# Gates and value spread of the last two tiles on ScalarE, key and value weights split apart, constant products in groups of four, and a new order of the stages

**Profile.** How to read it: one execution, slowest core, us unless ns; L and a number is a source line. 1 busy time by engine, 2 the same in 40 slices (tenths; PEclk the granted TensorE clock), 3 DMA queues, 4 the chain that set the end, 5 groups by cost and what they waited for, 6 DMA issues and landing times.

```text
span 370.4 us, 11920 instructions
## 1 busy us (share of the span) xinstructions
PE 339.8 (92%) x4240; PEld 270.2 (73%) x4240; DVE 288.0 (78%) x857; ACT 247.9 (67%) x636; POOL 236.3 (64%) x393
## 2 busy tenths in 40 slices
PE   7787768999999999999999999999999998889785
PEld 5565456887778787887787887887877886577564
DVE  1357688899988988788888887898789788856643
ACT  1369667897988875977688768866975793251322
POOL 2240758465378567876688859866786576684480
PEclk9589699999999999999999999999999999999999
DMA  6583265752110210030012112000010001000000
GB/s 192 154 287 86 64 124 159 147 93 85 33 37 16 76 50 10 16 81 24 25 36 59 41 35 80 7 19 3 9 44 18 3 2 31 2 0 18 0 2 29
DMA packets 33337, 20.32 MB, mean 55 GB/s; under 512 B 12704, under 2 KB 32384, under 8 KB 33280
## 3 DMA queue, kind: packets, MB, share of 16 engines
q1 hardware_dynamic: 32832, 19.18, 19.6%
q10 hardware_dynamic: 448, 0.39, 0.4%
HBM read 18.47 MB, written 1.10 MB: 53 GB/s over the span
## 4 chain that ended last, share of the span: by engine, by line
PE 61%; POOL 15%; DVE 10%; issue 6%; ACT 3%; DMA 2%; SPq 1%; DVEq 0%; POOLq 0%; ACTq 0%
PE p_pt L559 6%; PE p_s L544 4%; PE p_r L781 2%; PE p_ct L504 2%; PE p_r L637 2%; PE p_r L587 2%; PE p_o L576 2%; PE p_s L546 2%; PE p_s L545 2%; PE p_kv L528 2%; PE p_kv L516 2%; PE p_r L606 2%; POOL c L1868 1%; POOL w_t L1936 1%; PE p_o L578 1%
## 5 line engine op out<-in xcount | busy, mean ns | idle before, releaser
L1077 ACT ACTIVATE prob_raw<-sm,neg_max 128x257 f32<-128x257 f32 x128 | 64.5, 505 | 3.6 <-DVE neg_max L1379 3.4
L1379 DVE CUSTOM_DVE_ANT_0 sm<-p_s,mask_b 128x257 f32<-128x257 f32 x128 | 51.8, 419 | 10.8 <-PE p_s L546 8.3
L1356 DVE SCALAR_TENSOR_TENSOR p_lo<-p_pt,p_hi 128x512 f16<-128x512 f32 x64 | 43.9, 686 | 5.0 <-ACT p_hi L1043 4.8
L1043 ACT ACTIVATE p_hi<-p_pt 128x512 f16<-128x512 f32 x64 | 37.9, 592 | 14.1 <-PE p_pt L559 13.9
L559 PE MATMUL p_pt<-ident,prob_raw 128*128 128x128 f32 x256 | 40.0, 279 | 2.4 <-DVE p_lo L1356 1.9
L1868 POOL TENSOR_TENSOR c<-ctx_s,c 128x384 f16<-128x384 f32 x32 | 29.8, 930 | 17.1 <-ACT c L1043 17.0
L559 PEld LDWEIGHTS p_pt<-ident,prob_raw 128*128 128x128 f32 x256 | 27.8, 141 | 6.3 <-issue 3.9
L1401 DVE COPY o_raw<-p_o 32x64 f32<-32x64 f32 x128 | 27.4, 214 | 5.2 <-PE p_o L578 2.1
L576 PE MATMUL p_o<-v_s,p_hi 128*128 128x64 f16 x256 | 29.2, 194 | 1.3 <-DVE p_lo L1356 1.3
L1043 ACT ACTIVATE c_t<-p_ct 128x768 f16<-128x768 f16 x32 | 25.8, 805 | 5.9 <-PE p_ct L504 5.8
L578 PE MATMUL p_o<-v_s,p_lo 128*128 128x64 f16 x256 | 29.1, 194 | 0.0
(11 more groups left out here) (304 smaller groups left out, 1200.1 us busy)
## 6 DMA issues: line engine op xcount, KB each, us to landing
ctx_s<-in_ctx SPq DMA_DIRECT2D x32, 192.0 KB, 2.6
mask_b<-mask_dram SPq DMA_DIRECT2D x32, 64.2 KB, 3.1
w_n<-in_w SPq DMA_DIRECT2D x2, 1024.0 KB, 8.4
qkvff_n<-in_qkvff SPq DMA_DIRECT2D x1, 1280.0 KB, 6.8
xq<-in_x SPq DMA_DIRECT2D x8, 128.0 KB, 2.0
xr<-in_x SPq DMA_DIRECT2D x8, 128.0 KB, 2.7
out<-qkvff_n SPq DMA_DIRECT2D x8, 128.0 KB, 2.5
vl<-vl_dram SPq DMA_DIRECT2D x4, 224.0 KB, 6.1
```

Source lines behind the costliest of these rows:

```text
L1043: return nc.scalar.activation(o, i, ACT.Copy, scale=scale)
L1077: nc.scalar.activation(prob[:, par, g, :], sm[:, g, :], ACT.Exp, bias=neg_max[:, g:g + 1], scale=-1.0, accum_out=sums[:, b, g:g + 1]).then ...
L1356: return v.scalar_tensor_tensor(out=o, in0=x, scalar=scale, in1=high, op0=ALU.mult, op1=ALU.subtract)
L1379: v.tensor_tensor_reduce(sm[:, g, :], p_s[half][:, 0:M], mask_b[:, b, :], -(HD ** -0.5), HUGE, ALU.add, ALU.min, neg_max[:, g:g + 1]).then ...
```

**Starting point.**

| what | value |
|---|---|
| time, median of 3 runs | 372.52 us (372.05 to 373.54) |
| the profiled execution's own time | 373.25 us |
| its span in the trace | 370.4 us |
| TensorE busy | 339.8 us (92%) |
| VectorE busy | 288.0 us (78%) |
| ScalarE busy | 247.9 us (67%) |
| GpSimd busy | 236.3 us (64%) |

**Reference program.**

```python
def block(x, context, mask):
    # cross-attention, 16 heads of 16
    q, k, v = heads(layernorm(x) @ Wq), heads(context @ Wk), heads(context @ Wv)
    p = softmax(where(mask, q @ k.T * 16 ** -0.5, lowest))
    x = x + merge(p @ v) @ Wo
    # retention, 16 heads of 16, with xpos rotation and a decay mask
    z = layernorm(x)
    q, k, v, ff = split(rms_norm(z) @ w_qkvff.T)
    y = ((rotate(q) @ rotate(k).T) * 16 ** -0.5 * decay) @ v
    y = head_norm(y) * gn_w + gn_b
    y = (silu(z @ w_gated.T + b_gated) * y) @ w_proj.T + b_proj
    x = x + z + gelu(ff) @ w_ff.T + y
    # feed-forward with ternary weights
    z = layernorm(x)
    return x + gelu(z @ ternary(W1).T + b1) @ ternary(W2).T + b2
```

**Patch.**

- The gates (`gate_w`, `gate_o`) and the spread of the values into blocks (`vbd`) of tiles 6 and 7 move from GpSimd to ScalarE, where one operation becomes two and four copies with a scale per partition. The other six tiles keep them on GpSimd.
- The key weights and the value weights are split into high and low parts in an operation each, on ScalarE and on VectorE, and keys and values each wait for their own. ScalarE issues the loads of the key weights behind the first copy of transposed context, and no longer as its first instructions.
- The first context is transposed ahead of the constant products, which are 24 and eight groups of four instead of 36.
- The order of the stages is new on all engines and in the queue of loads. The feed-forward layer and parts of the retention stand in other places of a step; in the first tile the queries of all four batches are spread ahead of the reciprocal root of tile 1's layernorm (`q_norm, 1`) on GpSimd, which stood between those of batch 1 and batch 2.

The diff, cut to what is spoken of:

```diff
--- before.py
+++ after.py
...
-                (load_context, 0, 1): [(load_masks,), (load_wq,), (load_xq, 0), (load_last,),
-                                       (load_value_weights,), (load_context, 0, 2), (store_mask,),
-                                       (load_qkvff,), (load_vectors,), (load_mask, 0, 0),
-                                       (store_last_values,), (load_mask, 0, 1), (load_ffn,), (load_gated,)],
-                (load_mask, 0, 2): [(load_first_values,)],
-                (load_context, 1, 3): [(load_projections,)],
+                (load_context, 0, 1): [(load_xq, 0), (load_masks,), (load_wq,), (load_last,),
+                                       (load_value_weights,), (load_context, 0, 2), (store_mask,)],
+                (load_xq, 1): [(load_qkvff,), (load_vectors,)],
+                (load_mask, 0, 0): [(store_last_values,)],
+                (load_mask, 0, 1): [(load_ffn,)],
+                (load_context, 1, 1): [(load_gated,)],
+                (load_mask, 0, 3): [(load_context, 1, 2), (load_first_values,)],
+                (load_mask, 1, 0): [(load_projections,)],
                 (load_context, 2, 1): [(load_tables,)],
...
 
             def warm_up():
                 pe.wait_ge(sem("constants_ready"), 1)
-                keep_busy(36)
+                keep_busy(24)
+
+            def keep_warm(k):
+
+                keep_busy(4)
 
...
                 if n == 0:
-                    pe.wait_ge(sem("wkv_split"), 2)
+                    pe.wait_ge(sem("wk_in"), 66)
...
                 pe.wait_ge(sem("k_lo_ready"), n + 1)
+                if n == 0:
+                    pe.wait_ge(sem("wv_in"), 66)
                 for j in range(2):
...
+            context_transposed(0, 0)
             warm_up()
+            keep_warm(0)
+            keep_warm(1)
+            keep_warm(2)
+            keep_warm(3)
+            keep_warm(4)
+            keep_warm(5)
+            keep_warm(6)
+            keep_warm(7)
             last_transposed()
             last_products()
 
             moved = {
-                (context_transposed, 0, 1): [(Q, 0)],
+                (XT, 0): [(context_transposed, 0, 1)],
...
-                (ACC, 5): [(probs_transposed, 7, 3, 1)],
-                (TR, 6): [(attend, 7, 3, 0), (attend, 7, 3, 1), (QK, 6)],
-                (GA, 6): [(OT, 7), (T3, 5), (WO, 7), (VR, 6)],
-                (FFN, 6): [(Ha, 5), (wait_busy, 0), (Hb, 5)],
-                (T2, 6): [(wait_busy, 1), (O2, 5), (TR, 7)],
+                (attend, 7, 2, 0): [(Y, 5), (scores, 7, 3, 2)],
+                (OT, 6): [(attend, 7, 2, 1), (WO, 6)],
+                (probs_transposed, 7, 3, 0): [(scores, 7, 3, 3)],
+                (YT, 5): [(ACC, 5)],
+                (probs_transposed, 7, 3, 1): [(TR, 6)],
+                (attend, 7, 3, 1): [(QK, 6), (GA, 6), (OT, 7)],
+                (T3, 5): [(WO, 7), (VR, 6), (FFN, 6)],
+                (Ha, 5): [(wait_busy, 0)],
+                (Hb, 5): [(T2, 6), (wait_busy, 1)],
+                (O2, 5): [(TR, 7)],
                 (ST, 6): [(GA, 7)],
                 (Y, 6): [(QK, 7), (wait_busy, 2)],
-                (T2, 7): [(FFN, 7), (YT, 6)],
-                (ST, 7): [(ACC, 6)],
-                (Y, 7): [(wait_busy, 3), (wait_busy, 4), (wait_busy, 5), (T3, 6), (Ha, 6), (Hb, 6), (YT, 7)],
-                (ACC, 7): [(O2, 6), (T3, 7), (wait_busy, 6), (Ha, 7), (Hb, 7), (O2, 7)],
+                (ACCff, 6): [(VR, 7), (T2, 7), (FFN, 7)],
+                (YT, 6): [(ST, 7)],
+                (ACC, 6): [(Y, 7), (wait_busy, 3), (wait_busy, 4), (wait_busy, 5)],
+                (Hb, 6): [(YT, 7)],
+                (ACC, 7): [(O2, 6)],
+                (T3, 7): [(wait_busy, 6)],
             }
-            run = runner(moved, [])
+            run = runner(moved, [(context_transposed, 0, 0)])
 
             def step(t):
...
                 run(scores, t, 0, 0)
                 run(scores, t, 0, 1)
                 run(keys, t, 1)
-                run(attend, t - 1, 2, 1)
-                run(probs_transposed, t - 1, 3, 1)
-                run(ST, t - 3)
+                run(attend, t - 1, 3, 1)
                 run(scores, t, 0, 2)
                 run(scores, t, 0, 3)
                 run(values, t, 1)
-                run(Y, t - 3)
+                run(T3, t - 3)
                 run(context_transposed, t, 3)
-                run(attend, t - 1, 3, 0)
...
+            def gates(u):
+                act.wait_ge(sem("gate_ready"), u + 1)
+                act.wait_ge(sem("y_t_ready"), u)
+                act.wait_ge(sem("gate_w_ready"), u)
+                act.wait_ge(sem("gate_o_ready"), u)
+                act.wait_ge(sem("constants_ready"), 5)
+                for h in range(2):
+                    last = copy(gate_w[:, h, :], gate[:, h, :], gn_w2[:, h:h + 1])
+                last.then_inc(sem("gate_w_ready"), 1)
+                for h in range(2):
+                    last = copy(gate_o[:, h, :], gate[:, h, :], gn_b2[:, h:h + 1])
+                last.then_inc(sem("gate_o_ready"), 1)
+
+            def v_blocks(u):
+                act.wait_ge(sem("vr_ready"), u + 1)
+                act.wait_ge(sem("y_done"), u)
+                act.wait_ge(sem("vbd_ready"), u)
+                act.wait_ge(sem("masks_in"), 32)
+                for b in range(TB):
+                    last = copy(vbd[:, :, b, :], vr[:, :].rearrange("p (g n) -> p g n", g=G), batch_mask[:, b:b + 1])
+                last.then_inc(sem("vbd_ready"), 1)
 
...
-            def wkv_high():
+            def wk_high():
                 act.wait_ge(sem("wk_in"), 64)
+                copy(wkv_hi[:, 0:3, :], wkv32[:, 0:3, :], W_UP).then_inc(sem("wk_in"), 1)
+
+            def wv_high():
                 act.wait_ge(sem("wv_in"), 64)
-                copy(wkv_hi[:, :, :], wkv32[:, :, :], W_UP).then_inc(sem("wkv_split"), 1)
+                copy(wkv_hi[:, 3:6, :], wkv32[:, 3:6, :], W_UP).then_inc(sem("wv_in"), 1)
 
...
-            key_weights()
 
             moved = {
-                (context_high, 0, 0): [(wkv_high,)],
-                (context_taken, 0, 0): [(last_key_high,), (XT, 0)],
-                (context_high, 0, 2): [(Q, 0), (keys_high, 0, 0)],
-                (context_taken, 0, 1): [(weights, 0, 'qkvff', 0), (exps, 0, 0, 0)],
-                (values_high, 0, 0): [(weights, 1, 'qkvff', 1), (exps, 0, 0, 1), (weights, 2, 'qkvff', 2),
-                                      (exps, 0, 0, 2)],
-                (context_taken, 0, 2): [(weights, 3, 'qkvff', 3), (weights, 4, 'qkvff', 4),
-                                        (probs_high, 0, 0, 0)],
+                (context_taken, 0, 0): [(key_weights,), (wk_high,)],
+                (context_high, 0, 2): [(wv_high,)],
+                (context_taken, 0, 1): [(last_key_high,), (XT, 0), (context_high, 0, 3), (Q, 0)],
+                (keys_high, 0, 0): [(weights, 0, 'qkvff', 0), (exps, 0, 0, 0), (exps, 0, 0, 1)],
+                (values_high, 0, 0): [(weights, 1, 'qkvff', 1), (weights, 2, 'qkvff', 2), (exps, 0, 0, 2)],
+                (context_taken, 0, 2): [(context_high, 1, 0), (weights, 3, 'qkvff', 3),
+                                        (weights, 4, 'qkvff', 4), (probs_high, 0, 0, 0)],
                 (probs_high, 0, 0, 1): [(weights, 5, 'qkvff', 5), (keys_high, 0, 2), (abs_sums, 0),
-                                        (weights, 6, 'gated', 0), (context_high, 0, 3), (abs_sums, 1)],
-                (exps, 0, 1, 1): [(weights, 7, 'means', 0), (context_high, 1, 0)],
-                (exps, 0, 1, 3): [(values_high, 0, 2), (XT, 1), (context_high, 1, 1), (context_taken, 0, 3)],
-                (probs_high, 0, 1, 0): [(keys_high, 0, 3), (Q, 1), (probs_high, 0, 1, 1)],
-                (exps, 0, 2, 2): [(probs_high, 0, 2, 0), (exps, 0, 2, 3)],
-                (values_high, 0, 3): [(weights, 8, 'w1', 0)],
-                (context_taken, 1, 1): [(weights, 9, 'w1', 1)],
-                (exps, 0, 3, 0): [(probs_high, 0, 2, 1)],
-                (exps, 0, 3, 1): [(weights, 10, 'w2', 0)],
-                (values_high, 1, 0): [(weights, 11, 'w2', 1)],
-                (probs_high, 0, 3, 1): [(weights, 12, 'wff', 0)],
+                                        (weights, 6, 'gated', 0), (abs_sums, 1)],
+                (exps, 0, 1, 1): [(weights, 7, 'means', 0)],
+                (exps, 0, 1, 3): [(values_high, 0, 2), (context_high, 1, 1), (XT, 1), (context_taken, 0, 3)],
+                (exps, 0, 2, 0): [(Q, 1), (probs_high, 0, 1, 1), (context_taken, 1, 0)],
+                (exps, 0, 2, 2): [(context_high, 1, 2)],
...
+                (probs_high, 7, 3, 1): [(TR, 6)],
+                (VR, 6): [(v_blocks, 6)],
+                (FFN, 6): [(gates, 6), (Ha, 5)],
                 (squares_sum, 7): [(Hb, 5)],
                 (TR, 7): [(y_squares, 6)],
-                (VR, 7): [(last_r_queries,)],
+                (VR, 7): [(last_r_queries,), (v_blocks, 7)],
                 (FFN, 7): [(GA, 7)],
```

(166 more changed lines are left out.)

595 lines of the change are left out of this document (331 added, 264 removed).

**Forecast.** TensorE was taken as busy nearly all the time from the eighth to the 33rd slice, leaving gains only at start and end: +1.5 - 2.9 - 1.4 - 0.7 = -3.5 us, so 372.5 becomes 369.0 us, range 363.5 to 375.0.

**Effect.** Change in run time: +1.4%.

The changed kernel takes 378.54 us in the median (375.83 to 380.14, 4 runs) against 372.92 us (372.05 to 373.54, 4 runs): a ratio of 1.0145, with a 95% interval from 1.0082 to 1.0208. The predicted 369.0 us, and the range up to 375.0, were missed on the slow side.

What follows compares the result with a forecast made beforehand.

Steps and rivals of the forecast that it cites:

- a later start: Start: first context transposed ahead of the constant products, these ending at 16.5 us; first scores near 24.5 us, 1.5 us later.
- a stall of the first tile that goes: First tile: batch 2's scores no longer wait 2.93 us for spread queries behind tile 1's reciprocal root on GpSimd; -2.9 us.
- GpSimd freed of the gates and the value spread at the end: End: tile 7's gates off GpSimd free about 1.4 us; tile 6's gates and value spread, partly hidden, add -0.7 us.
- the stretch in which TensorE is busy nearly throughout: Eighth to 33rd slice: a new order can gain nothing and only lose; no term in the sum.
- way to a slower kernel: Constant products all at 0.195 us, nothing catching up, gaps in the dense middle: 3 us each, 375 us; slower has chance 0.25.

**Why the prediction was wrong.**

The changed kernel took 378.54 us where 369.0 had been forecast. The forecast summed a later start (+1.5), a stall of the first tile that goes (-2.9), and GpSimd freed of the gates and the value spread at the end (-1.4 and -0.7), and took the rest as unchanged.

**The main cause was not in the sum.** It is a wait for one transfer, the last context row's values of tiles 1 to 7, which the changed queue of loads issues late for the work that needs them. At 80 us the kernel was 3.2 us ahead of the kernel before, but these values were issued at 69.55 us, against 68.26 before. GpSimd stood 4.66 us for them, until 80.67 us; TensorE was idle for 3.2 us and then had its clock at 0.50 for 6.8 us. Between 80 and 90 us the lead of 3.2 became a lag of 2.8. With these loads issued at 58.16 us, where the queue stood empty, and nothing else changed the kernel took 373.82 us: 4.7 of the 5.6 us are this wait with what follows from it.

The failed step is what the forecast made of the stretch in which TensorE is busy nearly throughout (65 to 305 us of the kernel before). It said that a new order can only lose there, and then put that loss at nothing in the sum, and at 3 us in its way to a slower kernel. The changed kernel lost 8.4 us from 80 to 320 us, 6.0 of them behind this wait. The row was there to be read: the kernel before waited 1.61 us for the same transfer at 79.02 us, on an engine off the path, so there was little room, and the change moves this very load behind others.

It is not the lead alone that met a fixed transfer. With the gates and the value spread back on GpSimd, the profiled execution had a slow start and was only 0.6 us ahead at 80 us; the values were issued 2.6 us later, too, at 72.17 us, GpSimd stood 4.33 us, TensorE 2.7, and 4.6 us were lost. The changed order of GpSimd also puts the scaling of tile 0's attended values behind that wait, where it had been ahead (76.13 us before, 81.72 in the changed kernel). How much is the place of the load and how much this order of GpSimd was not tried apart; loading early takes both away.

**The start.** Forecast: first scores 1.5 us later. They came 0.25 us later (23.12 for 22.87 us) in the profile, where the clock held. For that case the mechanism was right, with two sizes off: the 56 products took 7.94 us and not the 9.5 or so that were counted, and from their end to the first scores it was 8.9 us and not 8. That it came out so near is in part luck, as in other executions the clock falls. All six profiled kernels with the new start run the same work there. In four the clock held and the first scores came at 22.9 to 23.4 us. In two it fell at 17.4 us, while TensorE worked on the key and value of the last context row, and they came at 26.04 and 26.07 us. With the values loaded early, one of these two, the times lie in two groups about 2.6 us apart (371.8 to 372.9 and 374.7 to 375.4). With these values loaded early, the gates back on GpSimd and the products, the first transpose and the key weight loads as before, twelve times lie in one group with a median of 370.90 us; with the new start the same kernel had 374.14 us. These two were measured apart, each beside the kernel before (373.15 and 372.63 us); by the ratios to it the new start costs 2.5 us in the median. Where its clock held, in the profiled execution, it gains nothing either: 368.8 us of span against 368.6 with the old start. That the falling clock makes the two groups is likely from this, and not shown for the executions that were not profiled.

The Trainium skill's page "TensorE: Matmul & The Clock Gate", section "What's actually happening", says that the number of slow matmuls at a kernel's start varies from run to run. The traces agree: the same 56 products took from 7.71 to 8.37 us in the six profiles. In the two in which the clock fell at 17.4 us they took longest, 8.36 and 8.37 us; in the other four it was 7.71 to 8.15.

**The stall of batch 2.** Forecast -2.9 us. It went: from 30 to 40 us the changed kernel gained 2.7 us. This step was right; its gain was then lost at 80 us. Another 1.3 us that no term held came from 40 to 80 us; the clock was low for 6.8 us around 40 us in the profile before (37.7 to 44.6) and for 3.4 in that of the changed kernel.

**The dense middle.** Forecast no change. Besides the wait at 80 us, the new order loses 2.4 us from 90 to 320 us, and 2.3 us with the values loaded early; 1.1 of it is one wait of TensorE for VectorE's mask and maximum at 196 us, and the rest was not traced to a wait. The forecast's way to a slower kernel had 3 us for all gaps of this kind; the loss at 80 us alone is twice that.

**The end.** Forecast -2.1 us, measured +1.0. The forecast priced what GpSimd gives up (1.4 and 0.7 us) and put nothing for the same work on ScalarE. At tile 6 ScalarE is on the path: the four copies of the value spread (1.70 us for 1.89 on GpSimd) stand ahead of the gelu of its retention, and the four copies of the gates (1.2 us from the first start to the next operation) between that and the gelu of tile 5's hidden layer. The hidden layer's gelu comes 2.8 us later behind the copy of tile 6's values, and from that copy of the values (`vr`) to the end it is 46.8 to 47.1 us in four profiles with the copies on ScalarE and 45.8 in four with them on GpSimd. The medians do not resolve it (with the gates and the value spread back on GpSimd 377.53 us for 378.54, and with the values loaded early as well 374.14 for 373.82). At tile 7, where GpSimd's 1.4 us were to be saved, from the root of its head norm to the end it is 19.9 us against 20.1 before: with the gates gone, GpSimd stood 1.5 us for VectorE's cast of the hidden layer instead.

Summed over the profile of the changed kernel: +0.8 at 30 us, -4.0 up to 80, +6.0 up to 90, +2.4 up to 320, +0.9 up to 360; 6.1 us, for a span that is 6.2 longer.

**What to carry to other kernels.**

When a change reorders a queue of loads, set down for each load when it is issued and when it is needed, before and after: here the work came 3 us earlier and the load 1.3 us later, and a wait of 1.6 us on an engine off the path became one of 4.7 us that TensorE stood behind. Such a wait is not mended by keeping TensorE busy: with 30 products of constants in its place and the clock at full speed the kernel took 378.22 us, against 378.54 without them. And before work goes to an engine with a low busy share, read what that engine does in the same few us: 67% busy over the span of the kernel before says nothing on tile 6.

**What was not expected of the hardware.**

- The clock can fall while TensorE is at work: with the values loaded early it went from 1.00 to 0.50 at 17.4 us, with TensorE busy for 2.54 of the 3 us from 14 to 17. In the profile of the changed kernel TensorE was busy for the same 2.54 us there, and the clock held. This may be what makes two groups of times some 2.6 us apart.
- How long the clock stays down behind the same stall differs as well: 6.8 us in one profile of the changed kernel, 3.4 in the other, which lost 6.0 and 4.3 us from 80 to 90 us.
